# Side turn inside the set, scaling on ScalarE, four product buffers and a 16-set ring in a DLRM interaction kernel

## The diff under test

- TensorE's side turn stands after `main_a` of the block's first set instead of before it, and its slot follows in the same order. The transpose of the 33rd field for the next tile moves into a side turn, in a bank of that turn, and VectorE copies it out instead of ScalarE.
- There are four buffers of `x` instead of three. VectorE's order is product, remainder, sums, product, remainder, so that a product is formed up to four sets ahead.
- The scaling of the softmax goes from VectorE (four operations by 100/total) to ScalarE (four operations by 1/total); the factor 100 is multiplied into the weights of the tower once.
- `diag` holds 16 sets instead of 32, and is filled in four parts of 8 sets (16 operations for a tile instead of 8).
- At the head 16 warm-up matmuls instead of 40 stand before the first transposes, with 4 more after each of the first two transposes; the index sum is split, so that the first 16 columns come first; ScalarE makes the wrapped columns of three of the first four sets; the first products come ahead of the third and fourth transposes on TensorE.

```diff
-    X_RING, SPLIT_RING, FM_RING = 3, 3, 3
+    X_RING, SPLIT_RING, FM_RING = 4, 3, 3
     FIELD_RING, EMB_RING, EMB_SEMS = 12, 13, 4
     GATHER_AHEAD = 3
     WHOLE = 2
-    WARM_UP = 40
+    WARM_UP, WARM_BETWEEN = 16, 4
+    FIRST_INDEX = 16
+    LAST_TURN = 4
...
-    DIAG_FIRST = 2 * BSETS
-    DIAG_PIECES = 2 * GROUPS
+    DIAG_RING, DIAG_PART = 4 * BSETS, 2 * BSETS
+    DIAG_PIECES = GROUPS * TSETS // DIAG_PART
...
         for s in range(SETS):
+            turns.append(("A", s))
             if s == 2:
                 turns.append(("S", 0))
             if s % BSETS == 0 and s > 0:
                 turns.append(("S", s // BSETS))
-            turns += [("A", s), ("B", s)]
+            turns.append(("B", s))
...
-        def last_tile(e):
-
-            return e // TSETS + 1 if e % TSETS == 0 and e // TSETS + 1 < TILES else None
+        def side_last(m):
+
+            return m // TBLOCKS + 1 if m % TBLOCKS == LAST_TURN and m // TBLOCKS + 1 < TILES else None
...
-            def wrap_first(v):
-                to = fields[:, 0, GROUPS * v:GROUPS * (v + 1), :]
+            def wrap_first():
+                to = fields[:, 0, 0:GROUPS, :]
                 dve.wait_ge(last_copied, 1)
-                nc.vector.tensor_copy(to[:, :, KEPT:FIELDS], last_t[:, 0, GROUPS * v:GROUPS * (v + 1)].rearrange(
+                nc.vector.tensor_copy(to[:, :, KEPT:FIELDS], last_t[:, 0, 0:GROUPS].rearrange(
                     "p (g o) -> p g o", o=1)).then_inc(first_wrapped, 1)
-                dve.wait_ge(first_copied, v + 1)
+                dve.wait_ge(first_copied, 1)
                 nc.vector.tensor_copy(to[:, :, FIELDS:WRAPPED], to[:, :, 0:SHIFTS]).then_inc(first_wrapped, 1)
 
             def product(s):
                 n, v = s // BSETS, s % BSETS
                 if n == 0:
-                    dve.wait_ge(first_copied, v + 1)
-                    dve.wait_ge(first_wrapped, 2 * (v + 1))
+                    dve.wait_ge(first_copied, 1 + SIDE_COPIES * v)
+                    dve.wait_ge(first_wrapped, 2)
...
             def side_sums(m):
-                n = side_final(m)
+                n, T, at = side_final(m), side_last(m), slot("S", m)
                 if n is not None:
-                    at = slot("S", m)
                     final(n, main_psum[:, at + 1:at + 3, :])
-
-            square = weights[:, 0:FIELDS * WRAPPED].rearrange("p (i j) -> p i j", j=WRAPPED)
+                if T is not None:
+
+                    dve.wait_ge(last_filled, T + 1)
+                    wait(dve, fields_copied, SIDE_COPIES * (TBLOCKS * (T - 1) - 1))
+                    nc.vector.tensor_copy(last_t[:, T % 2, :], main_psum[:, at + 1, 2 * MOVING:2 * MOVING + P]).then_inc(
+                        last_copied, 1)
...
-            def softmax_norm(T):
+            def softmax_scale(T):
 
                 dve.wait_ge(exp_done, T + 1)
-                nc.vector.reciprocal(total[:, 1:2], total[:, 0:1]).then_inc(scale_step, 1)
-                dve.wait_ge(scale_step, 2 * T + 1)
-                nc.vector.tensor_scalar(total[:, 2:3], total[:, 1:2], 100.0, None, ALU.mult).then_inc(scale_step, 1)
-                dve.wait_ge(scale_step, 2 * T + 2)
-                wait(dve, weights_turned, T)
-                scale = total[:, 2:3]
-                low_rows = SHIFTS + 1
-                for to, source in (
-                        (normed[:, 0:low_rows, :], square[:, 0:low_rows, 0:KEPT]),
-                        (normed[:, low_rows:KEPT, SHIFTS:KEPT], square[:, low_rows:KEPT, SHIFTS:KEPT]),
-                        (normed[:, low_rows:FIELDS, 0:SHIFTS], square[:, low_rows:FIELDS, FIELDS:WRAPPED]),
-                        (normed[:, KEPT, SHIFTS:KEPT], square[:, SHIFTS:KEPT, KEPT])):
-                    nc.vector.tensor_scalar(to, source, scale, None, ALU.mult).then_inc(normed_ready, 1)
+                wait(dve, normed_ready, NORM_OPS * T)
+                nc.vector.reciprocal(total[:, 1:2], total[:, 0:1]).then_inc(scale_ready, 1)
...
-            nc.vector.tensor_tensor(index[:, TILES:TILES + SETS], ids_raw[:, TILES:TILES + SETS],
-                                    base[:, 0:1].to_broadcast([P, SETS]), ALU.add).then_inc(index_ready, 1)
+            for part in (slice(TILES, TILES + FIRST_INDEX), slice(TILES + FIRST_INDEX, TILES + SETS)):
+                nc.vector.tensor_tensor(index[:, part], ids_raw[:, part],
+                                        base[:, 0:1].to_broadcast([P, part.stop - part.start]), ALU.add).then_inc(
+                                            index_ready, 1)
...
-            wrap_first(0)
+            wrap_first()
             product(0)
-            wrap_first(1)
             product(1)
-            wrap_first(2)
-            wrap_first(3)
+            product(2)
             for e in range(0, SETS, 2):
                 T, t = e // TSETS, e % TSETS
-                if e + 2 < SETS:
-                    product(e + 2)
-                m = side_before(e)
+                if e + 3 < SETS:
+                    product(e + 3)
+                if e > 2:
+                    remainder(e + 1)
+                m = side_within(e)
                 if m is not None:
                     side_sums(m)
-                if e + 3 < SETS:
-                    product(e + 3)
                 if t == 0 and T >= 1:
                     softmax_max(T - 1)
-                if e + 1 >= WHOLE:
-                    remainder(e + 1)
+                if 0 < e < SETS - 4:
+                    product(e + 4)
                 if e + 2 < SETS:
                     remainder(e + 2)
+                if e == 0:
+
+                    remainder(3)
+                    product(4)
                 if t == 0 and T >= 1:
-                    softmax_norm(T - 1)
+                    softmax_scale(T - 1)
                 if t == 2 and T >= 1:
                     softmax_turn(T - 1)
                 if e == 2 * BSETS:
                     dve.wait_ge(tower_loaded, 80)
                     nc.vector.tensor_tensor(w1[:, 0, :], w1[:, 0, :], w1[:, 2, :], ALU.add).then_inc(w1_summed, 1)
+                    nc.vector.tensor_scalar(w1[:, 1, :], w1[:, 1, :], 100.0, None, ALU.mult).then_inc(w1_summed, 1)
...
+                if v > 0:
+                    nc.scalar.activation(to[:, :, FIELDS:WRAPPED], source[:, :, 0:SHIFTS], ACT.Copy).then_inc(
+                        first_copied, 1)
+                    act.wait_ge(last_copied, 1)
+                    nc.scalar.activation(to[:, :, KEPT:FIELDS], last_t[:, 0, GROUPS * v:GROUPS * (v + 1)].rearrange(
+                        "p (g o) -> p g o", o=1), ACT.Copy).then_inc(first_copied, 1)
...
-            def fill_diag(T, g, sets):
+            def fill_diag(T, part, g):
 
                 act.wait_ge(weights_turned, T + 1)
-                wait(act, final_filled, TBLOCKS * T)
-                q = slice(TSETS * g, TSETS * (g + 1))
-                nc.scalar.activation(diag[q, sets, g, :], normed_t[q, sets, :], ACT.Copy).then_inc(diag_ready, 1)
+                wait(act, final_filled, TBLOCKS * T + 2 * (part - 1))
+                q, at = slice(TSETS * g, TSETS * (g + 1)), DIAG_PART * (part % 2)
+                nc.scalar.activation(diag[q, at:at + DIAG_PART, g, :],
+                                     normed_t[q, DIAG_PART * part:DIAG_PART * (part + 1), :], ACT.Copy).then_inc(
+                                         diag_ready, 1)
 
             def diag_pieces(e):
 
-                T, t = e // TSETS - 1, e % TSETS - BSETS
-                if T < 0 or t < 0:
+                T, t = e // TSETS - 1, e % TSETS
+                if T < 0:
                     return
-                if t < BSETS:
-                    for g in (t, t + 1):
-                        fill_diag(T, g, slice(0, DIAG_FIRST))
-                elif t < BSETS + 2 * GROUPS:
-                    fill_diag(T, (t - BSETS) // 2, slice(DIAG_FIRST, TSETS))
+                if BSETS <= t < 2 * BSETS:
+                    for g in (t - BSETS, t - BSETS + 1):
+                        fill_diag(T, 0, g)
+                elif t >= DIAG_PART:
+                    fill_diag(T, t // DIAG_PART, t % DIAG_PART // 2)
...
+            def normalize(T, part):
+                act.wait_ge(scale_ready, T + 1)
+                wait(act, weights_turned, T)
+                to, source = norm_parts[part]
+                nc.scalar.activation(to, source, ACT.Copy, scale=total[:, 1:2]).then_inc(normed_ready, 1)
...
-                m = side_before(e)
+                relu("A", e)
+                if e == 0:
+                    copy_first(BSETS - 1)
+                m = side_within(e)
                 if m is not None:
                     copy_side(m)
-                relu("A", e)
-                if e + 2 < SETS:
+                if t == 2 and T >= 1:
+                    for part in (1, 2, 3):
+                        normalize(T - 1, part)
+                if 0 < e < SETS - 2:
                     make_high(e + 2)
                 if t == 0 and T >= 1:
```

(114 more changed lines are left out.)

4 lines of the change are left out of this document (removed).

## What the kernel has to compute

```python
e = jnp.stack([tbl_f[ids[:, f]] for f in range(33)], axis=1)     # (1024, 33, 128)
row, col = np.triu_indices(33, k=1)                              # 528 pairs
inner = e[:, row] * e[:, col]
fm = relu(einsum('bpd,ad->bpa', inner, attn_W) + attn_b)
scores = einsum('ba,bpa->bp', gnn_feature, fm)
attn = softmax(scores, axis=1)
attn_output = einsum('bp,bpd->bd', attn, inner) * 100.0
h = concatenate([gnn_feature, attn_output, gnn_feature], axis=1)
h = maximum(h @ W_top1 + b_top1, 0)                              # 384 -> 512
h = maximum(h @ W_top2 + b_top2, 0)                              # 512 -> 256
y = h @ W_top3                                                   # 256 -> 1
```

## Baseline

| what | value |
|---|---|
| time, median of 3 | 1255.94 us (1254.12 to 1256.07) |
| the profiled execution: time, span | 1254.24 us, 1252.4 us |
| TensorE busy | 1224.8 us, 98% of the span |
| VectorE busy | 1110.7 us, 89% |
| ScalarE busy | 1010.8 us, 81% |
| GpSimd busy | 448.9 us, 36% |
| granted clock of TensorE | 1.00 in every stretch |
| gather of embedding rows, median from issue to landing | 2.9 us |
| product of one set (L338), mean | 2346 ns |
| remainder of one set (L345), mean | 1619 ns |
| relu of half a set (L468), mean | 1142 ns |

### Profiler output for the unedited kernel

One profiled execution on the slowest core, in us unless ns is written; L12 is line 12 of the kernel. 1 busy time (PEld: TensorE's weight loads), 2 busy tenths in 40 slices (PEclk: granted clock), 3 DMA queues, 4 the chain that ended last, 5 costly groups with the idle time before them and its releaser, 6 DMA issues.

```text
span 1252.4 us, 22399 instructions
## 1 busy us (share of the span) xinstructions
PE 1224.8 (98%) x9156; PEld 916.1 (73%) x9156; DVE 1110.7 (89%) x726; ACT 1010.8 (81%) x1062; POOL 448.9 (36%) x400
## 2 busy tenths in 40 slices
PE   7999999999999999999999999999999999999999
PEld 6677767777777776777777777777767777677766
DVE  4888899999999999899999999999999999999963
ACT  3788789887898888888888878888888888888762
POOL 7755432323433334332442332532332332331000
PEclk9999999999999999999999999999999999999999
DMA  3100000000000000000000000000000000000000
GB/s 97 26 18 16 14 16 12 18 13 14 18 15 15 18 14 16 18 14 14 18 16 13 18 17 11 20 16 12 18 15 12 19 18 12 16 18 10 1 1 1
DMA packets 10638, 20.79 MB, mean 17 GB/s; under 512 B 5029, under 2 KB 5802, under 8 KB 10538
## 3 DMA queue, kind: packets, MB, share of 16 engines
q0 software_dynamic: 8448, 17.32, 5.5%
q1 hardware_dynamic: 1946, 2.05, 0.6%
q10 hardware_dynamic: 144, 0.00, 0.0%
HBM read 19.34 MB, written 0.00 MB: 15 GB/s over the span
## 4 chain that ended last, share of the span: by engine, by line
PE 84%; DVE 11%; ACT 3%; issue 2%; DVEq 0%; POOL 0%; ACTq 0%; POOLq 0%
PE main_psum L602 21%; PE scores_psum L638 16%; PE main_psum L592 14%; PE main_psum L594 12%; PE main_psum L593 12%; DVE x L338 6%; PE main_psum L655 3%; DVE low L345 3%; PE main_psum L726 2%; PE main_psum L669 2%; ACT fm L468 1%; DVE normed_t L396 1%; ACT high L476 1%; PE main_psum L677 1%; DVE neg_max L370 0%
## 5 line engine op out<-in xcount | busy, mean ns | idle before, releaser
L468 ACT ACTIVATE fm<-main_psum,attn_bias 128x1056 f32<-128x1056 f32 x512 | 584.4, 1142 | 190.7 <-PE main_psum L594 185.6
L338 DVE TENSOR_TENSOR x<-fields 128x2112 f32<-128x2112 f32 (+1 forms) x257 | 602.1, 2346 | 78.5 <-PE main_psum L594 38.8
L242 POOL DMA_INDIRECT emb<-table,index x256 | 375.4, 1466 | 625.5 <-PE main_psum L655 564.5
L592 PE MATMUL main_psum<-high,attn_w_high 128*128 128x352 f32 x1016 | 409.3, 403 | 11.2 <-DVE low L345 10.6
L345 DVE TENSOR_TENSOR low<-x,high 128x1408 fp32r<-128x1408 f32 x254 | 400.7, 1619 | 3.9 <-ACT high L476 3.6
L602 PE MATMUL main_psum<-x,attn_w 128*128 128x352 f32 x1028 | 357.7, 470 | 9.3 <-ACT fm L468 7.5
L476 ACT ACTIVATE high<-x 128x1408 fp32r<-128x1408 f32 x254 | 348.4, 1372 | 4.6 <-DVE x L338 4.6
L594 PE MATMUL main_psum<-low,attn_w_high 128*128 128x352 f32 x1016 | 328.4, 323 | 0.0
L593 PE MATMUL main_psum<-high,attn_w_low 128*128 128x352 f32 x1016 | 327.5, 322 | 0.0
L592 PEld LDWEIGHTS main_psum<-high,attn_w_high 128*128 128x128 f32 x1016 | 191.1, 188 | 105.7 <-ACT fm L468 28.4
L638 PE MATMUL scores_psum<-fm,gnn_col 128*32 128x264 f32 x4096 | 254.4, 389 | 0.0
(11 more groups left out here) (60 smaller groups left out, 330.8 us busy)
## 6 DMA issues: line engine op xcount, KB each, us to landing
emb<-table,index POOLq DMA_INDIRECT x256, 2.9
w<-w_top SPq DMA_DIRECT2D x1, 768.0 KB, 4.5
gnn<-gnn_t SPq DMA_DIRECT2D x1, 512.0 KB, 3.5
w<-w_top SPq DMA_DIRECT2D x1, 512.0 KB, 5.4
weighted<-ids_cols SPq DMA_DIRECT2D x1, 132.0 KB, 2.3
last_emb<-table,index POOLq DMA_INDIRECT x8, 4.1
attn_w<-attn_w_t SPq DMA_DIRECT2D x1, 64.0 KB, 2.0
out<-result SPq DMA_DIRECT2D x4, 0.9 KB
```

The source lines that it names most:

```text
L242: nc.gpsimd.indirect_dma_start(out=emb[:, n % EMB_RING, v, :], out_offset=None, in_=table, in_offset=bass.IndirectOffsetOnAxis(ap=index[:, ...
L338: nc.vector.tensor_tensor(to.rearrange("p (g k i) -> p g k i", g=rows, k=SHIFTS), left, right, ALU.mult).then_inc(product_ready, 1)
L468: nc.scalar.activation(fm[:, s % FM_RING, HALF * part:HALF * (part + 1)].rearrange("p (c n) -> p c n", c=3), main_psum[:, at:at + 3, 0:CHU ...
L592: nc.tensor.matmul(to, attn_w_high[:, :], h, start=True, stop=False)
```

## A guess before measuring

The prediction took TensorE, busy 98% of the span, as the bound. Head 4.7, slots 7 and tile ends 6.5 us sum to 18.2 us saved, giving 1237.7 us, between 1230 and 1246 us.

## Timing with the edit

Faster: a run takes 2.3% less time than it did.

The changed kernel takes 1226.83 us (1226.69 to 1227.36) against 1256.01 us for the kernel before on the same chip; the ratio is 0.9772, with a 95% interval of 0.9755 to 0.9789. The span of the profiled executions fell from 1252.4 to 1224.9 us, by 27.5 us; the medians are 29.2 us apart, because the profiled execution of the kernel before was 1.8 us quicker than its median.

The account below looks back on a forecast made before the run.

Parts of the forecast that it names:

- TensorE bounds; only waits and the head can give: Whole kernel: TensorE is busy 98% of the span, so the change can only remove waits and shorten the head.
- The head: Kernel start: 16 warm-up matmuls instead of 40 let the first products start earlier, 4.7 us saved by the second block.
- The slots: First tile: with the side turn behind `main_a`, TensorE's 11 waits for ScalarE's relu (7.5 us) go, 7 us saved.
- The tile ends: Seven tile ends: VectorE loses the scaling and runs up to one product further ahead; 6.5 of about 8.9 us saved.
- The end: Last scores through the tower: TensorE's work back to back, which stays; the copies into `diag` come in time.
- The counter-case: All 64 blocks: ScalarE and VectorE make TensorE wait 0.5 us each, 32 us, time 1270 us; chance of slower 0.04.

## Afterwards

### Why the prediction was right in direction and 11 us short

**Main cause.** The kernel went from 1256.01 to 1226.83 us, where 1237.7 us was forecast. (A set is 4 rows of the batch; a block is 4 sets, with one side turn of TensorE, which turns gathered rows and forms weighted sums; a tile is 32 sets and ends with a softmax. For each set VectorE makes a product and later a remainder, and TensorE needs both.) Half of the 27.5 us of span came behind the first tile, 14.1 us, or 2.0 us for each of seven tiles, most of it in the two blocks behind each tile end; 6.6 us came up to the first scores and 7.3 us in the rest of the first tile; the end gave 0.5 us back. The gain of 14.1 us belongs to three parts of the change together: VectorE's new order (one remainder ahead of the side turn's sums instead of both behind them), the side turn inside the set, and the fourth product buffer. The stretch from the scores of set 30 to those of set 252 took

| | side turn first | side turn inside the set |
|---|---|---|
| old order | 1033.8 us (kernel before) | 1068.1 us |
| new order | 1032.8 us | 1019.7 us (changed kernel) |

where the row of the old order has three buffers and that of the new order four, and all but the kernel before have the rest of the change. The order with its buffer alone gained 1 us of the 14, and the place of the side turn alone lost 34. The distances of the side turns show where, in us:

| | ordinary block | the two blocks behind a tile end |
|---|---|---|
| kernel before | 18.30 | 19.57, 19.50 |
| changed kernel | 18.25 | 19.27, 18.27 |
| side turn inside the set, old order, three buffers | 19.13 | 20.23, 19.13 |
| side turn first, new order, four buffers | 18.31 | 19.38, 19.26 |

The extra time of the second block is gone in both kernels whose side turn stands inside the set; but with the old order VectorE then comes late in every block, by 0.88 us. In that kernel VectorE also has an idle time of 2 us in each block, in which it can catch up, so the row does not show that the place of the side turn alone would cure a tile end.

With the side turn late, VectorE must do a remainder before it waits for the side turn's sums; with VectorE's sums late, TensorE must not want the side turn's slot back at once, as it did with the turn first (4.7 us of waits for the sums and 3.9 us for the 33rd field's copy, in its rows of idle time). And with the new order but three buffers the kernel took 1435.3 us: the product then waited for TensorE in 235 of its turns, 265.5 us in all.

**"TensorE bounds; only waits and the head can give."** Right. It is 99% busy after.

**The head, forecast 4.7 us: measured 6.6 us at the first scores and 7.4 us two sets later.** The mechanism was right: with the 40 warm-up matmuls alone put back the kernel took 1231.5 us, 4.7 us more, and its first scores came 4.8 us later. The first product started at 8.56 us and not near 9.5, and the first product of the second block at 23.48 us where 24.3 was forecast. On that mark the gain is 5.5 us against the 4.7 forecast, mostly because the first gather, issued at 4.98 us, was used at 7.57 us already, where the forecast had it land near 8.2 us. TensorE gained about 1 us more than VectorE: before, `main_a` behind the first side turn had also waited 0.80 us for the relu.

**The slots, forecast 7 us: right.** With the side turn alone put back ahead of `main_a`, TensorE waited ten times for the relu again, and the stretch from set 2 to set 30 took 6.6 us more, of the 6.5 us that the change had gained there (128.12 to 121.65 us).

**The tile ends, forecast 6.5 us: this is the step that failed.** The stretch with the seven tile ends gained 14.1 us, and this is 7.6 of the 9.3 us by which the forecast gain of 18.2 us fell short of the 27.5 us of span.

Its size was taken from TensorE's row of idle time, 8.9 us over fourteen waits, 0.64 us each. The distances of the side turns say 1.28 and 1.21 us for the two blocks behind one tile end, together 2.5 us, as against 1.3 us by the row. The row counts only from the modelled end of the last matmul: of the three waits behind that tile end it lacks one and has 0.51 and 0.79 us for the others, where the weight loads have 0.68, 1.07 and 1.35 us. Their row, 23.2 us in 22 waits, is in the same view of the kernel before.

As the cause the forecast named two things, the scaling that leaves VectorE and a product further ahead. With the four scaling operations back on VectorE the changed kernel took 1226.5 us, so moving them gave nothing once the rest was in place: there they stand behind the remainder that TensorE needs, and of their 1.4 us 0.87 us fit into idle time that VectorE had before its next remainder. What they cost in the kernel before is not known. There VectorE had no idle time from 319 to 345 us, the scaling stood in this stretch (323.37 us), and TensorE's waits at 330.93 and 341.85 us lie behind it; no run takes the scaling away from the old order alone. The product further ahead pointed at a right part, and the fourth buffer is needed for it; but with the new order and the buffer alone the stretch gained 1 us. That the place of the side turn, counted only for the first tile, decides here as well was not in the forecast.

The turn of the 33rd field, which had waited for the exponentials, was no part of it: with it put back in its old place the stretch took 1018.8 us, as against 1019.7.

**The end, forecast unchanged: right within 0.5 us.** What was missed is small and ran the other way: ScalarE's four scaling operations, 1.78 us, stand ahead of the tower's first relu. With the scaling on VectorE the end was 0.4 us shorter.

**The counter-case, 0.5 us of wait in each block and 1270 us.** It did not happen, but it is close to what the change is without VectorE's new order: with the old order, three buffers and the late side turn TensorE waited 56 times for the remainder, a block took 0.88 us more, and the kernel took 1275.8 us.

Still open: a tile end after the change costs 1.0 us (19.28 against 18.25 us), with TensorE's waits for the relu behind ScalarE's exponentials and scaling. The scaling is not the whole of it, since with it back on VectorE the two blocks took 18.63 and 19.08 us, together no less; no run moves the exponentials. The ring of 16 sets in `diag` was not tried by itself. Which of the order and the fourth buffer is missing in the old-order run was not told apart, as both were undone there.

### What to carry to other kernels

Price a wait of TensorE by the distance between two equal marks of its work (here the side turns), with and without the wait; its row of idle time had 1.3 us for a tile end where the distances grew by 2.5 us. Two in-order engines that hand work to each other are tuned as a pair: try a new order of one with the new place of the other, since each half alone may show nothing (1 us) or a loss (34 us). Ask of an operation where it stands in its engine's queue, and how much idle time the engine has before the next item that is waited for, and not only how long it takes: 1.4 us of scaling cost nothing behind the awaited remainder, with 0.87 us idle ahead of the next.

### What the runs showed of the hardware

TensorE's granted clock fell in a head with a long wait. With the 33rd field's turn put back, the engine stood idle for 6.36 us before 22.86 us; its granted clock was 1.00 of full speed in the stretch before, 0.94 from 17 to 19 us, and 0.50 from 19 to 25 us, the lower of its two levels (1.2 GHz of 2.4). Six fp32 matmuls of `main_b` at 23.09 us then took 3.19 us, against 2.04 us in the same kernel at 12.68 us. With the side turn first the same fall came with a shorter wait: 3.28 us idle before 21.56 us, and granted clocks of 1.00 from 19 to 21 us, 0.74 from 21 to 23 us and 0.50 from 23 to 25 us. In the changed kernel, whose longest such wait in the head is 1.20 us, every stretch read shows 1.00.

The record also shows 1.00 where the engine was slower. From 2 to 4 us and from 4 to 6 us the changed kernel's warm-up shows a granted clock of 1.00 and 11 and 12 matmuls, and from 6 to 8 us 18 matmuls; the kernel before has 11, 16 and 20, and 21 from 8 to 10 us. "TensorE: Matmul & The Clock Gate" in the Trainium skill says in its Part 1, on the HAM clock gate, that "the default state is throttled, and activity releases the throttle". Both the counts at the start and the fall behind the idle time agree with it; the granted clock of the first stretches does not.
